# Nine warming products instead of seven, and batch 0's LoRA stack loaded four ring loads later

**Profile.** The page is one execution under the profiler, slowest core; times in us unless marked ns, Lnnn a source line. Parts: engine busy times, 40 slices in busy tenths (PEclk is TensorE's granted clock), DMA queues, the critical chain, the costliest instruction groups (busy, mean ns, idle before and its releaser), DMA issues.

```text
span 417.4 us, 5183 instructions
## 1 busy us (share of the span) xinstructions
PE 408.5 (98%) x1821; PEld 335.8 (80%) x1821; DVE 301.1 (72%) x444; ACT 244.9 (59%) x405; POOL 72.8 (17%) x134
## 2 busy tenths in 40 slices
PE   8999999999999999999999999999999999999994
PEld 7888867888888887888888788888878888877883
DVE  5856769699489989695758646566847476478866
ACT  6726364557894778666836457664644876443323
POOL 4530000000000000060026040003513001730133
PEclk9999999999999999999999999999999999999998
DMA  8861387747535433000011510000140000201012
GB/s 285 279 272 42 134 285 287 270 134 234 187 100 174 174 139 102 0 0 2 0 31 53 202 52 0 0 2 31 51 152 0 2 0 5 98 0 50 2 48 103
DMA packets 13457, 41.55 MB, mean 100 GB/s; under 512 B 2790, under 2 KB 2806, under 8 KB 12280
## 3 DMA queue, kind: packets, MB, share of 16 engines
q1 hardware_dynamic: 13288, 40.97, 27.7%
q10 hardware_dynamic: 144, 0.26, 0.2%
HBM read 35.71 MB, written 5.51 MB: 99 GB/s over the span
## 4 chain that ended last, share of the span: by engine, by line
PE 86%; DMA 5%; DVE 4%; ACT 2%; issue 1%; SPq 1%; DVEq 0%
PE bank L1542 37%; PE bank L1473 21%; PE bank L1398 20%; DMA q_pool<-stage_h 3%; PE bank L1447 2%; PE bank L1477 2%; PE bank L1420 1%; SPq L438 1%; DVE work L1138 1%; DMA raw<-in_ent 1%; PE bank L1433 1%; DMA amp<-in_wc 1%; PE bank L1578 1%; PE bank L1500 1%; PE bank L1575 1%
## 5 line engine op out<-in xcount | busy, mean ns | idle before, releaser
L1542 PE MATMUL bank<-h_h,stage_h 128*128 128x512 f32 x128 | 50.2, 392 | 0.0
L1473 PE MATMUL bank<-x_h,mb_h 128*128 128x512 f32 x128 | 49.9, 390 | 0.0
L1542 PE MATMUL bank<-h_h,stage_l 128*128 128x512 f32 x128 | 49.8, 389 | 0.0
L1542 PE MATMUL bank<-h_l,stage_h 128*128 128x512 f32 x128 | 49.8, 389 | 0.0
L1473 PE MATMUL bank<-x_h,mb_l 128*128 128x512 f32 x128 | 49.8, 389 | 0.0
L1473 PE MATMUL bank<-x_l,mb_h 128*128 128x512 f32 x128 | 49.8, 389 | 0.0
L569 POOL TENSOR_TENSOR raw<-raw,fold 128x512 f32<-128x512 f32 x12 | 16.7, 1421 | 176.5 <-PE bank L1542 156.2
L610 ACT ACTIVATE h_h<-raw 128x1024 fp32r<-128x1024 f32 x15 | 15.8, 1061 | 25.3 <-DMA raw<-in_ent 17.7
L1542 PEld LDWEIGHTS bank<-h_h,stage_h 128*128 128x128 f32 x128 | 24.0, 188 | 5.2 <-issue 0.2
L1542 PEld LDWEIGHTS bank<-h_l,stage_h 128*128 128x128 f32 x128 | 24.0, 188 | 5.2 <-issue 0.2
L531 POOL TENSOR_TENSOR corr<-var,newton_a 128x2 f32<-128x2 f32 (+2 forms) x11 | 10.8, 986 | 99.4 <-DVE var L1208 98.8
(11 more groups left out here) (269 smaller groups left out, 1064.1 us busy)
## 6 DMA issues: line engine op xcount, KB each, us to landing
raw<-in_ent SPq DMA_DIRECT2D x24, 512.0 KB, 4.4
work<-in_ent SPq DMA_DIRECT2D x8, 512.0 KB, 4.2
raw<-in_path SPq DMA_DIRECT2D x6, 512.0 KB, 3.8
raw<-in_xr SPq DMA_DIRECT2D x3, 1024.0 KB, 4.9
out<-raw SPq DMA_DIRECT2D x12, 256.0 KB, 2.5
amp<-in_xt SPq DMA_DIRECT2D x2, 1024.0 KB, 5.9
path_t<-in_xt SPq DMA_DIRECT2D x2, 1024.0 KB, 5.8
fold<-in_ap SPq DMA_DIRECT2D x7, 256.0 KB, 5.2
```

Source lines behind the costliest of these rows:

```text
L1473: nc.tensor.matmul(dst, a[:, k, c], v[:, k, :], start=k == 0 and n == 0, stop=False)
L1542: last = nc.tensor.matmul(dst, a, v, start=k == 0 and p == 0, stop=k == KT - 1 and p == 2)
```

**Old kernel.**

| | before |
|---|---|
| median of 3 runs | 419.09 us (418.74 to 419.19) |
| the profiled execution | 419.22 us, span 417.4 us |
| TensorE busy | 408.5 us (98%) |
| VectorE, ScalarE, GpSimd busy | 301.1, 244.9, 72.8 us |
| chain that ended last | PE 86%, DMA 5%, DVE 4%, ACT 2% |
| HBM traffic over the span | 35.71 MB read, 5.51 MB written |

**Task.**

```python
H = x @ W.T + ((x @ A[idx].T) @ Bm[idx].T) * scalings[idx]     # per batch, rank 16
amp = sigmoid(H @ amp_w + amp_b)
ph = tanh(H @ ph_w + ph_b) * pi
h = (cos(ph) + sin(ph)) * amp
for l in range(2):
    ent = (h @ ent_w[l] + ent_b[l]) @ ent_pw[l] + ent_pb[l]     # 512 -> 2048 -> 512
    h = layer_norm(h + ent, ln3_g[l], ln3_b[l])
    t = [h @ path_w[l][p] + path_b[l][p] for p in (0, 1)]
    interf = sum(t[p] * (cos(phase[l][p]) + sin(phase[l][p])) for p in (0, 1))
    h = layer_norm(h + interf, ln4_g[l], ln4_b[l])
out = x + h
```

**Change tried.** Two constants change. The warming loop makes nine products of 128x128 by 128x128 in place of seven (the profile shows two matmul instructions for each). The load of `q_stack` for batch 0, with the two waits ahead of it, stands behind ring load 12 instead of ring load 8 (loads are counted from 0).

```diff
-        WARM = 7
+        WARM = 9
...
-                if g == 2 * RING:
+                if g == 3 * RING:
                     sp.wait_ge(const_done, 5)
                     sp.wait_ge(pooled, PARTS * 16)
                     load_stack(0)
```

**Estimate beforehand.** The prediction took TensorE, busy in 98% of the span, to bound the kernel. It summed 419.09 - 1.6 (clock) - 0.7 (ring load wait) = 416.8 us and predicted 416.9 us, range 416.2 to 418.8 us.

**After the run.** Change in run time: -0.46%.

| | before | after |
|---|---|---|
| median of 20 runs each, same chip | 418.97 us (416.66 to 419.75) | 416.70 us (416.18 to 419.02) |
| ratio, 95% interval | | 0.9954 (0.9941 to 0.9966) |
| the profiled execution | 419.22 us, span 417.4 us | 416.80 us, span 415.0 us |
| TensorE busy | 408.5 us | 406.5 us |
| chain that ended last | PE 86%, DMA 5% | PE 87%, DMA 4% |

The kernel is 2.27 us faster by the medians, and by 2.4 us in the two profiles. The rows of after that answer to the earlier trace rows: the timeline (start, length, engine, line) and the chain of waits (start, length).

A forecast was written before the change was run, and what follows sets the result against it.

The forecast's parts named there:

- an earlier rise of TensorE's clock: First twelve fold products: 2.4 GHz comes earlier, at most 2.77 us to win, estimated 1.6 us net of the later start.
- a ring load no longer held back: Ring load issued at 52.70 us behind the stack load: once that is moved, TensorE's 0.7 us wait for h_l goes.
- the idle closes: Before the first fold product: four more warming instructions, 0.96 us, fill the 0.59 us TensorE idles there.
- The price of the later start: Start of the fold: the added warming instructions may delay the first fold product by up to 0.4 us.
- the one queued behind the pool writes: TensorE's other wait for h_l: 0.3 us, put down to the ring load queued behind the pool writes, and stays.
- until 60 us the chain of waits leaves TensorE for ring loads only: First 60 us of the kernel: the chain was said to leave TensorE only for the ring loads.
- The way to a slower kernel: No earlier clock rise, front 0.4 us later, early ring loads slow pool writes by 0.6 us: 419.4 us; slower 0.04.

**Why the prediction was right, and where it was not.**

The forecast was 416.9 us, from 1.6 us for an earlier rise of TensorE's clock and 0.7 us for a ring load no longer held back. Measured was 416.70 us against 418.97 us, 2.27 us less.

**The main cause is the clock: after nine warming products TensorE's clock was up early in nearly every execution, after seven in fewer than half, and an early rise is worth some 1.85 us.** With seven warming products the profiled execution ran its first twelve fold products at the pace of 1.2 GHz (5.49 us), and after the change at that of 2.4 GHz for the most part (3.14 us). The level is read from the pace, as the granted clock reads 1.00 in both. TensorE goes without a gap from the fold to the products that the pool writes wait for, so the writes start 1.70 us earlier (32.94 instead of 34.64 us). With the nine products alone the median went from 418.39 to 417.18 us, a ratio of 0.998 (0.9962 to 0.9999), and 11 of 12 runs were early, where the kernel before had 13 of 29. The term was 1.6 us and the two profiles give 1.70 us, but that they agree so closely is luck: the profiles hold 2.35 us for the first twelve products and a start 0.77 us later, of which 0.70 us is a slower first load and not the change.

**What it missed: the rise is a matter of chance, and the change shifts the odds.** The step "the idle closes" was given as the way to the early rise, and one profile of before was taken for all its executions. In the profile after the idle stretch was still there (0.50 against 0.59 us), because the first load took 0.70 us longer, and the clock rose early. With the stack load moved and seven warming products left, a profile shows an idle stretch of 0.61 us and the same twelve products in 3.02 us. So the times of the kernel before fall into two groups some 1.85 us apart (medians of 417.02 and 418.87 us), and it depends on the execution which one it lands in. In the four sets of its runs, 4 of 20, 13 of 29, 11 of 23 and 6 of 17 were under 418.0 us; after the change 19 of 20 were at or under 417.42 us. The size of the gain hangs on those odds: the nine products alone gave 1.21 us where the kernel before was early in 13 of 29 runs, while the whole change gave 2.27 us where it was early in 4 of 20. A total so near to the 2.3 us forecast is thus in part luck of the draw. An estimate by the means of the 20 runs each (418.77 and 416.82 us, 1.94 us apart) comes close: the share of early runs rose from 4 to 19 of 20, which is 0.75 x 1.85 = 1.39 us, less 0.15 us for the later start and plus 0.64 us for the moved load (both below), 1.88 us.

That the time goes by when the fold ends, the eight profiles show together. The last of the 84 products that follow the first twelve ends between 27.07 us (the stack load moved alone) and 29.80 us (nine products, fold held back). From there to the end of the span it is 387.6 to 388.0 us in all six kernels with the stack load in its old place, and 387.1 us in both with it moved. So the rest of the kernel hardly varies, the moved load is worth 0.4 to 0.9 us of it, and the other differences arise before. The pace is not strictly one of two: the twelve products took from 2.97 to 5.49 us in these eight profiles, with 3.79 us once with nine and 4.76 us once with nine held back.

The Trainium skill, page "TensorE: Matmul & The Clock Gate", section "Part 1: The HAM clock gate (the "warmup" mystery)", says that the activity monitor runs freely and does not start anew with the kernel, so that the number of products at the low clock differs between executions of one kernel. These runs agree that it differs: 5.49 and 3.02 us for the same twelve products after the same seven warming products. That the phase of the monitor is the cause, no run here shows.

**Why nine raises the odds is only half settled.** With nine products and the fold held back for 0.75 us of idle, 6 or 7 of 12 runs were early, against 11 of 12 without the hold. That suggests that it takes the longer warming and little idle behind it, but twelve runs each are few, and with both changes made 19 of 20 runs were early although the profiled one idled 0.50 us. Eleven products, held back in the same way, left one of 12 runs above 418.50 us. Seven products started 0.56 us later (idle 0.26 us) had 8 of 12 early, seven with 1.56 us of idle 5 of 12; twelve runs each don't tell these from the kernel before. What rule turns activity into odds stays open.

**The price of the later start was small.** Forecast was up to 0.4 us, from four added instructions of 0.24 us each. They took 0.85 us (4.21 less 3.36 us), so the warming ends at 5.26 us, 0.27 us behind the 4.99 us at which the fold began before. With nine products alone the early runs lie 0.15 us above the early runs of before (417.17 against 417.02 us).

**The moved stack load: right in size, wrong in which wait.** SyncE's wait for the pool writes stood ahead of the stack load and of ring load 9, and ring load 8 was queued behind the writes themselves. TensorE waited twice for what is split from these two loads (h_l). The prediction gave the longer wait, 0.7 us, to the ring load held back by SyncE, and 0.3 us to the one queued behind the pool writes. It is the other way round: the longer one, 0.70 us, belongs to load 8 behind the writes and is still there (0.67 us); the 0.34 us of load 9 went (load 8 was issued at 40.52 us and split from 53.49 us on, load 9 at 52.70 and 56.85 us). What saved the sum is that a wait shown at 0.34 us stretched the step from 2.72 to 3.36 us, thus cost 0.64 us. That this comes so near to the 0.7 us forecast for another wait is luck. With the stack load moved alone the kernel was 0.65 and 0.62 us faster in the lower and upper group of times (416.37 against 417.02 us, 418.25 against 418.87 us); over all 12 runs the ratio of 0.9985 (0.9963 to 1.0007) does not resolve it. That load 8 could not gain is seen in its 13.0 us from issue to landing, where the median of the loads between 35 and 65 us is 4.4 us; after the change it still took 12.9 us. The prediction also said that until 60 us the chain of waits leaves TensorE for ring loads only. The pool writes are in it too, with 12.83 us from 39.40 us on, as is the first load of the kernel.

The Trainium skill, page "DMA: Bandwidth & Descriptors", section "Queues, rings and completion order", says that on each DMA engine the descriptors of one issuing queue are consumed in ring order. That agrees with load 8, issued 5.88 us after the first of the five pool writes (40.52 less 34.64 us) and landed only after they had ended (its split on ScalarE starts at 53.49 us, their end is at 52.23 us). No run here took the writes away to see load 8 alone.

**The way to a slower kernel did not come.** The prediction feared that the earlier ring loads slow the pool writes by 0.6 us. As far as load 8 behind the writes shows, they did not: from the first issue of a write to where load 8 could be split it is 53.49 - 34.64 = 18.85 us before and 51.77 - 32.94 = 18.83 us after.

**What to carry to other kernels.**

A constant at the start of a kernel can act on the odds of a clock rise rather than on the time of every execution: look at the sorted times of many runs for two groups, and compare group with group, before a mean shift of under half a per cent is read as an effect. Price a wait by the distance between the starts of the products around it less their usual length, and name which wait is which by its own row, not by the list of totals. A load that waits in an issuing engine's stream for something that it alone needs holds back the loads behind it, so it is better put later where its reader leaves room: here it was issued at 55.23 us and first read at 86.3 us.

**What the runs showed of the hardware that was not expected.**

The granted clock is shown as 1.00 in the stretch where TensorE plainly ran at half its rate. Rows of TensorE's timeline, before and then after:

```profile
6.86 1.91 PE L1420 MATMUL bank<-mb_h,x_l 128*128 128x512 f32 x4
8.57 1.91 PE L1420 MATMUL bank<-mb_l,x_h 128*128 128x512 f32 x4
```

```profile
6.90 1.08 PE L1420 MATMUL bank<-mb_h,x_l 128*128 128x512 f32 x4
7.82 1.08 PE L1420 MATMUL bank<-mb_l,x_h 128*128 128x512 f32 x4
```

Four products of 512 columns start 1.71 us before the next four in the first, so 0.43 us each, the pace of 1.2 GHz, and 0.92 us in the second, so 0.23 us each, near that of 2.4 GHz. Windows of before and then of the kernel with the stack load moved alone, 6 to 8 us (times busy on PE, PEld, DVE, ACT, POOL, then the clock, DMA share and GB/s):

```profile
6.00:8.00 2.00, 2.00 (x6) 1.60 (x5) 2.00 (x4) 1.63 (x3) 0.00 (x0) 1.00 0.97 334
```

```profile
6.00:8.00 2.00, 2.00 (x10) 1.64 (x10) 2.00 (x4) 1.71 (x3) 0.00 (x0) 1.00 1.05 360
```

Both say 1.00 and both say busy all the time, with 5 weight loads in 2 us in the first and 10 in the second. The count of products in a stretch, or the length of a group in the chain, tells which of the two levels the clock had; the granted clock and the busy time do not. The first load of the kernel took 3.56 us in one profile and 4.26 us in another, with no change to the loads, and that moves the start of the fold by 0.7 us from one execution to the next.
